# A state-space layer kernel on eight cores: u from normalised x, the convolution's first products on ScalarE, and a new order of calls

### What is the reference?

```python
def mamba_layer(x, p):
    in_w, cw, cb, xp_w, dtw, dtb, a_log, dp, ow, nw = p
    h = rmsnorm(x, nw)                       # x * rsqrt(mean(x*x) + EPS) * w
    xz = jnp.einsum('blh,ch->blc', h, in_w)
    u, z = jnp.split(xz, 2, axis=-1)
    u = jax.nn.silu(causal_conv(u, cw, cb))  # 4 taps for each channel, and a bias
    proj = jnp.einsum('bli,ci->blc', u, xp_w)
    dt_r, Bm, Cm = (proj[..., :R], proj[..., R:R + N], proj[..., R + N:])
    dt = jax.nn.softplus(jnp.einsum('blr,ir->bli', dt_r, dtw) + dtb)
    A = -jnp.exp(a_log)
    y = selective_scan(u, dt, A, Bm, Cm, dp) # h = exp(dt*A)*h + dt*u*B; y = sum(h*C) + u*D
    y = y * jax.nn.silu(z)
    return x + jnp.einsum('bli,hi->blh', y, ow)
```

### What was edited?

u is projected from the normalised x (hn) and no longer from x, so it needs no scaling afterwards: the call scale_u and its copy of the root (rs) go. u stays in PSUM, and the convolution's later taps read it there. The sums of the convolution are in SBUF (cv), and each chunk's first product with the bias is a ScalarE activation (base_taps) ahead of VectorE's nine other taps. The clipped value and its sigmoid are in PSUM. The calls on VectorE, ScalarE and GpSimd come in a new order; TensorE's order stays. set_a_next(s) is called one iteration later with the same layer. The list of semaphore names (u_scaled and rstd_made go, based comes) is left out here.

```diff
...
 UNITS = ST // STATES_PER_UNIT
-TAP_ORDER = tuple((j, back) for back in range(4) for j in range(JC))
+TAP_ORDER = tuple((j, back) for back in range(1, 4) for j in range(JC))
 TAPS = len(TAP_ORDER)
...
     hn = sb(st, "m_hn", [CP, 2, KC, W])
-    us = sb(st, "m_us", [128, JC, W])
-    rs = sb(st, "m_rs", [128, W])
-    eu = sb(st, "m_eu", [128, JW])
     ez = sb(st, "m_ez", [128, JW])
+    cv = sb(st, "m_cv", [128, JC, W])
     u = sb(st, "m_u", [128, 2, JC, W])
...
     def conv(j):
-        return ps[:, CONV_BANK, j * W:(j + 1) * W]
+        return cv[:, j, :]
+
+    def sig_u():
+        return ps[:, CONV_BANK, :JW]

     def three(bank):
...
         act.wait_ge(sem["logged"], s + 1)
-        if s:
-            act.wait_ge(sem["u_scaled"], s)
-        act.activation(rs[:, :], lg[:, :], ACT.Exp, scale=-0.5).then_inc(sem["rstd_made"], 1)
         act.activation(mean_of(), lg[:, :], ACT.Exp, scale=-0.5).then_inc(sem["rstd_placed"], 1)
...
     def scale_x(dve, s):
...
         if s >= 2:
+            dve.wait_ge(sem["u_made"], s - 1)
             dve.wait_ge(sem["z_made"], s - 1)
...
         pe.wait_ge(sem["folded"], s // GROUPS + 1)
-        if s >= GROUPS:
-            pe.wait_ge(sem["added"], s - GROUPS + 1)
+        pe.wait_ge(sem["normed"], s + 1)
         if s:
...
         for j in range(JC):
-            last = in_proj(pe, s, chunk(DT_BANK, j), j * 128, x[:, :, cols(s)])
+            last = in_proj(pe, s, chunk(DT_BANK, j), j * 128, hn[:, s % 2, :, :])
         last.then_inc(sem["u_made"], 1)
...
     def z_proj(pe, s):
...

-    def scale_u(dve, s):
-        if not there(s):
-            return
-        dve.wait_ge(sem["u_made"], s + 1)
-        dve.wait_ge(sem["rstd_made"], s + 1)
-        if s:
-            dve.wait_ge(sem["tapped"], TAPS * s)
-        dve.tensor_tensor(us[:, :, :], three(DT_BANK), bc(rs[:, :].unsqueeze(1), [128, JC, W]), ALU.mult).then_inc(sem["u_scaled"], 1)
-
     def conv_w(s, j, k):
...

+    def base_taps(act, s):
+        if not there(s):
+            return
+        act.wait_ge(sem["u_made"], s + 1)
+        weights_there(act, s)
+        if s:
+            act.wait_ge(sem["u_ready"], s)
+        for j in range(JC):
+            act.activation(conv(j), chunk(DT_BANK, j), ACT.Identity, bias=conv_w(s, j, 4), scale=conv_w(s, j, 3)).then_inc(sem["based"], 1)
+
     def taps(dve, s):
...
             return
-        if s:
-            dve.wait_ge(sem["split4"], s)
-        for i, (j, back) in enumerate(TAP_ORDER):
-            if back:
+        for j, back in TAP_ORDER:
+            if back == 1:
+                dve.wait_ge(sem["based"], JC * (s + 1))
+            if back > 1:
                 dve.wait_ge(sem["tapped"], TAPS * s + TAP_ORDER.index((j, back - 1)) + 1)
-                o = images(conv(j))[:, :, back:]
-                dve.scalar_tensor_tensor(o, images(us[:, j, :])[:, :, :N - back], conv_w(s, j, 3 - back), o,
-                                         ALU.mult, ALU.add).then_inc(sem["tapped"], 1)
-            else:
-                dve.wait_ge(sem["u_scaled"], s + 1)
-                dve.tensor_scalar(conv(j), us[:, j, :], conv_w(s, j, 3), conv_w(s, j, 4), ALU.mult,
-                                  ALU.add).then_inc(sem["tapped"], 1)
+            o = images(conv(j))[:, :, back:]
+            dve.scalar_tensor_tensor(o, images(chunk(DT_BANK, j))[:, :, :N - back], conv_w(s, j, 3 - back), o,
+                                     ALU.mult, ALU.add).then_inc(sem["tapped"], 1)

     def clip_u(dve, s):
...
         dve.wait_ge(sem["tapped"], TAPS * (s + 1))
-        dve.tensor_scalar(eu[:, :], ps[:, CONV_BANK, :JW], -LOG_RANGE, None, ALU.max).then_inc(sem["u_clipped"], 1)
+        dve.tensor_scalar(sig_u(), cv[:, :, :].rearrange("p j t -> p (j t)"), -LOG_RANGE, None, ALU.max).then_inc(sem["u_clipped"], 1)

     def clip_z(dve, s):
...
     def sigmoid(act, out, stepped, before, made):
-        act.activation(out[:, :], out[:, :], ACT.Exp, scale=-1.0).then_inc(stepped, 1)
+        act.activation(out, out, ACT.Exp, scale=-1.0).then_inc(stepped, 1)
         act.wait_ge(stepped, before + 1)
-        act.activation(out[:, :], out[:, :], ACT.Ln, bias=1.0).then_inc(stepped, 1)
+        act.activation(out, out, ACT.Ln, bias=1.0).then_inc(stepped, 1)
         act.wait_ge(stepped, before + 2)
-        act.activation(out[:, :], out[:, :], ACT.Exp, scale=-1.0).then_inc(made, 1)
+        act.activation(out, out, ACT.Exp, scale=-1.0).then_inc(made, 1)

     def exp_u(act, s):
...
         act.wait_ge(sem["u_clipped"], s + 1)
-        sigmoid(act, eu, sem["u_steps"], 2 * s, sem["u_exped"])
+        sigmoid(act, sig_u(), sem["u_steps"], 2 * s, sem["u_exped"])

     def exp_z(act, s):
...
         act.wait_ge(sem["z_clipped"], s + 1)
-        sigmoid(act, ez, sem["z_steps"], 2 * s, sem["z_exped"])
+        sigmoid(act, ez[:, :], sem["z_steps"], 2 * s, sem["z_exped"])

     def silu_u(dve, s):
...
             dve.wait_ge(sem["y_summed"], UNITS * (s - 2) + 1)
-        dve.tensor_tensor(u_of(s).rearrange("p j t -> p (j t)"), eu[:, :], ps[:, CONV_BANK, :JW], ALU.mult).then_inc(sem["u_ready"], 1)
+        dve.tensor_tensor(u_of(s).rearrange("p j t -> p (j t)"), cv[:, :, :].rearrange("p j t -> p (j t)"), sig_u(), ALU.mult).then_inc(sem["u_ready"], 1)

     def silu_z(dve, s):
...
             for s in range(-2, STEPS):
+                read_pool(pool, s + 1, 2)
+                exponents(pool, s + 1, 7)
+                read_pool(pool, s + 1, 3)
+                read_pool(pool, s + 1, 4)
+                read_pool(pool, s + 1, 5)
+                read_pool(pool, s + 1, 6)
                 read_pool(pool, s + 1, 7)
+                exponents(pool, s + 2, 4)
+                exponents(pool, s + 2, 5)
                 read_pool(pool, s + 2, 0)
-                exponents(pool, s + 2, 4)
+                exponents(pool, s + 2, 6)
                 read_pool(pool, s + 2, 1)
-                exponents(pool, s + 2, 5)
-                read_pool(pool, s + 2, 2)
-                read_pool(pool, s + 2, 3)
-                exponents(pool, s + 2, 6)
-                read_pool(pool, s + 2, 4)
-                read_pool(pool, s + 2, 5)
-                exponents(pool, s + 2, 7)
-                read_pool(pool, s + 2, 6)

         @block.tensor
         def _(pe):
...
             act.preload_act_table_set(LOG_EXP_TABLES)
             fold_norm(act, 0)
             set_a(act, 0)
-            for s in range(-1, STEPS + 1):
+            for s in range(0, STEPS + 1):
+                decays(act, s - 1, 5)
+                decays(act, s - 1, 6)
+                square(act, s)
+                copy_rows(act, s - 1, 1)
+                set_a_next(act, s)
+                root(act, s)
+                decays(act, s - 1, 7)
+                unit_decays(act, s - 1, 4)
                 fold_norm_next(act, s)
+                base_taps(act, s)
                 unit_decays(act, s - 1, 5)
-                set_a_next(act, s + 1)
                 unit_decays(act, s - 1, 6)
                 exp_u(act, s)
                 exp_z(act, s)
...
                 decays(act, s, 2)
                 decays(act, s, 3)
                 decays(act, s, 4)
-                decays(act, s, 5)
-                decays(act, s, 6)
-                decays(act, s, 7)
-                square(act, s + 1)
-                copy_rows(act, s, 1)
-                unit_decays(act, s, 4)
-                root(act, s + 1)

         @block.vector
         def _(dve):
             for s in range(-1, STEPS + 1):
-                scan(dve, s - 1, 6)
-                split(dve, s)
-                series_dt(dve, s)
-                soften(dve, s)
-                scan(dve, s - 1, 7)
                 dt_u(dve, s)
                 drive(dve, s, 0)
+                scan(dve, s, 0)
+                silu_z(dve, s)
+                gate(dve, s - 1)
                 drive(dve, s, 1)
-                scan(dve, s, 0)
-                gate(dve, s - 1)
                 drive(dve, s, 2)
                 scan(dve, s, 1)
+                add_out(dve, s - 1)
                 scan(dve, s, 2)
-                add_out(dve, s - 1)
                 drive(dve, s, 3)
+                scale_x(dve, s + 1)
                 drive(dve, s, 4)
                 scan(dve, s, 3)
                 scan(dve, s, 4)
-                scale_u(dve, s + 1)
-                scale_x(dve, s + 1)
                 taps(dve, s + 1)
+                clip_z(dve, s + 1)
                 clip_u(dve, s + 1)
                 drive(dve, s, 5)
-                clip_z(dve, s + 1)
+                drive(dve, s, 6)
+                silu_u(dve, s + 1)
                 scan(dve, s, 5)
-                silu_u(dve, s + 1)
-                drive(dve, s, 6)
-                silu_z(dve, s + 1)
+                scan(dve, s, 6)
                 drive(dve, s, 7)
+                split(dve, s + 1)
+                series_dt(dve, s + 1)
+                soften(dve, s + 1)
+                scan(dve, s, 7)

 with ExitStack() as st:
```

(4 more changed lines are left out.)

### Where does the old version spend its time?

The page is one execution under the profiler, slowest core; times in us unless marked ns, Lnnn a source line. Parts: engine busy times, 40 slices in busy tenths (PEclk is TensorE's granted clock), DMA queues, the critical chain, the costliest instruction groups (busy, mean ns, idle before and its releaser), DMA issues. The chain is left out here.

```text
span 938.1 us, 17513 instructions; the slowest of 8 cores (931.3 to 938.1 us)
## 1 busy us (share of the span) xinstructions
PE 756.2 (81%) x5642; PEld 646.5 (69%) x5642; DVE 697.9 (74%) x1709; ACT 553.7 (59%) x1722; POOL 400.9 (43%) x410
## 2 busy tenths in 40 slices
PE   4745876866859888888888898888888888888856
PEld 3644766755848777777777777777777777777745
DVE  2362322523037999999999999999999999999931
ACT  3142223123346777787777877778767787777721
POOL 1000000010005665666655666656666666556630
PEclk8856866765656999999999999999999999999985
DMA  8404203600000022020220201202012021000010
GB/s 183 98 1 118 71 3 89 182 1 0 1 1 1 1 62 62 1 61 2 62 62 1 61 10 53 62 2 61 25 38 62 1 63 38 24 2 1 1 37 5
DMA packets 17843, 37.70 MB, mean 40 GB/s; under 512 B 4471, under 2 KB 11920, under 8 KB 17528
## 3 DMA queue, kind: packets, MB, share of 16 engines
q1 hardware_dynamic: 17752, 36.59, 14.3%
HBM read 36.47 MB, written 0.11 MB: 39 GB/s over the span
## 5 line engine op out<-in xcount | busy, mean ns | idle before, releaser
L1765 POOL TENSOR_TENSOR m_hid<-m_hid,m_rows 128x432 f32<-128x432 f32 x256 | 280.8, 1102 | 249.8 <-DVE m_hid L1778 162.2
L1778 DVE TENSOR_TENSOR_SCAN m_hid<-m_decay,ps 128x432 f32<-128x432 f32 x256 | 261.0, 1040 | 2.0 <-ACT m_decay L1739 1.2
L1799 PE MATMUL ps<-m_hid,ident 128*128 128x216 f32 x1024 | 243.8, 366 | 2.3 <-POOL m_hid L1765 2.2
L1714 ACT ACTIVATE m_decay<-m_dt,m_a_neg 128x70 f32<-128x70 f32 x768 | 193.8, 340 | 8.7 <-DVE m_dt L1661 8.7
L1799 PEld LDWEIGHTS ps<-m_hid,ident 128*128 128x128 f32 x1024 | 175.7, 193 | 4.1 <-POOL m_hid L1765 3.8
L1756 DVE TENSOR_TENSOR ps<-m_dtu,ps 128x432 f32<-128x432 f32 x256 | 149.0, 605 | 4.4
L1727 POOL TENSOR_TENSOR m_exponent<-m_dt,m_a_neg 128x432 f32<-128x432 f32 x128 | 118.0, 922 | 0.0
L1686 PEld LDWEIGHTS ps<-m_parts,m_pick 96*128 96x128 bf16 x1024 | 50.4, 99 | 73.3 <-issue 70.4
L1686 PE MATMUL ps<-m_parts,m_pick 96*128 96x72 bf16 x1024 | 65.3, 197 | 41.6 <-ACT m_rows L1699 26.1
L1739 ACT ACTIVATE m_decay<-m_exponent 128x420 f32<-128x420 f32 x128 | 69.3, 542 | 32.2 <-POOL m_exponent L1727 32.2
L267 POOL MEMSET at_v<- 72x408 f32 x3 | 1.3, 435 | 145.3 <-POOLq L126 145.3
(11 more groups left out here) (282 smaller groups left out, 1205.0 us busy)
## 6 DMA issues: line engine op xcount, KB each, us to landing
m_w_in<-in_m_w_in SPq DMA_DIRECT2D x16, 576.0 KB
m_w_scan<-in_m_w_scan SPq DMA_DIRECT2D x16, 313.5 KB
m_w_mid<-in_m_w_mid SPq DMA_DIRECT2D x16, 223.5 KB
m_diag_d<-in_m_diag_d SPq DMA_DIRECT2D x16, 192.0 KB
moe_w<-in_moe_w SPq DMA_DIRECT2D x2, 1344.0 KB, 10.8
f_w<-in_f_w SPq DMA_DIRECT2D x4, 576.0 KB, 7.8
m_w_dt<-in_m_w_dt SPq DMA_DIRECT2D x16, 73.5 KB
f_w<-in_f_w SPq DMA_DIRECT2D x2, 384.0 KB
```

The source lines that it names most:

```text
L1714: last = act.activation(images(decay[:, s % 2, n, j, :])[:, :, 1:], images(dt[:, s % 2, j, :])[:, :, 1:], ACT.Exp, scale=a_neg[:, slot(s), ...
L1765: pool.tensor_tensor(mine, mine, spread(rows[:, s % 2, unit, :]), ALU.mult).then_inc(sem["pool_read"], 1)
L1778: dve.tensor_tensor_scan(unit_of(hid, s, unit).rearrange("p n j t -> p (n j t)"), unit_of(decay, s, unit).rearrange("p n j t -> p (n j t)" ...
L1799: last = pe.matmul(ps[:, Y_BANK, :JW], ident[:, :], hid[:, s % 2, n, :, :].rearrange("p j t -> p (j t)"), start=False, stop=unit == SUM_OR ...
```

### How long did it take before?

| | before |
|---|---|
| median of 3 runs | 942.72 us |
| profiled execution, its own time | 939.89 us |
| its span, slowest core (all cores) | 938.1 us (931.3 to 938.1) |
| mean granted TensorE clock of the cores | 0.869 to 0.886 |
| TensorE matmuls busy | 756.2 us (81%) |
| VectorE busy | 697.9 us (74%) |
| ScalarE busy | 553.7 us (59%) |
| GpSimd busy | 400.9 us (43%) |

### Faster or slower?

The edit cost 3.7% of the run time.

The changed kernel takes 976.44 us (median of 4 runs, 975.52 to 979.79) against 942.26 us for the kernel before on the same chip: a ratio of 1.037 (95% interval 1.034 to 1.040), 34 us slower. The forecast was 955 us, 930 to 970. Times told here are medians over all runs of a kernel, while the ratios leave out runs in which the cores of one die ran at a lower clock; without those runs no median moves by more than 0.6 us, but for the one of 1024.37 us (1022.7).

What follows compares the result with a forecast made beforehand. The prediction took VectorE to bound the state-space steps: 33 us leave it, but new waits cancel nearly all of that, and norm folding adds 17 us. With a little gained elsewhere, about 12 us more: 955 us, range 930 to 970.

Steps and rivals of the forecast that it cites:

- VectorE bounds the kernel, so what leaves it counts unless a wait takes its place: 32 state-space steps: VectorE busy in nearly all of 19.3 us, so work removed counts in full without new waits.
- 1.05 us of work a step leave VectorE: VectorE: scaling of u and three first products go, 1.25 us less about 0.2 for normalisation; 33 us in all.
- An ordinary step gains nothing or 0.1 us: Steps without norm folding: new waits of 0.45, 0.25 and 0.3 us use up nearly all of the 1.05 us.
- the chain from add_out to the taps: Root, normalisation, u's projection, three activations: taps start 4.75 us after add_out; VectorE has 4.3 us of calls, waits 0.45.
- For the sigmoid the forecast wrote 0.25 us: VectorE's wait for u's sigmoid, which ends 1.65 us after its clip starts, with 1.3 us of calls between.
- forecast as 0.3: Sum over states, gate and output projection before add_out, with a scan directly following its drive: another 0.3 us of waiting.
- The fold stands in the way, over 1.1 us in 15 steps, 17 us: Every second step: ScalarE's 1.75 us folding of the norm into next-layer weights delays the first products; 17 us more waiting.
- the forecast's 5.9: Steps with norm folding: through base_taps 3.9 us from the root, itself 2.0 us after add_out; VectorE has 2.65 us of work.
- The other side, waits that overlap, near 928 us: Strongest counter-case: waits each some 0.2 us shorter, 22 of 33 us stay, folding costs only 8; faster had chance 0.31.

Runs made afterwards that it cites:

- the one of 1024.37 us: The kernel before, own computation kept, with only the new order of calls on VectorE, ScalarE and GpSimd: 1024.37 us (1022.7 without the lower-clock runs).
- with the fold moved: The changed kernel with ScalarE's folding of the norm into the next layer's weights put behind the first products instead of ahead: 976.56 us, ratio 1.037.

### Why was the prediction wrong?

The main cause of the outcome is a term that the forecast put at nothing without giving a reason: TensorE's clock. Projecting u from the normalised x leaves TensorE idle for 1.03 us in each step while it waits for the root and the normalisation, and in 7 to 9 of a core's 30 full steps the granted clock then falls from 1.00 to 0.50 for about 7 us. Such a step takes 22.13 us instead of 20.21 (with the fold) or 19.57. With two idle products (matrix products that change no result) put into that gap, and nothing else altered, no step falls and the kernel takes 957.62 us instead of 976.44; with the same two products elsewhere in the step it takes 974.51. Filling the gap is worth 18.8 of the 34 us.

The Trainium skill, in "TensorE: Matmul & The Clock Gate", section "A second HAM failure mode: psum-queue depth-cycling", tells of a bf16 kernel, cycling through PSUM banks, whose TensorE is idle for short moments between groups of products, often enough that its clock goes back and forth between the two levels. The traces here agree in this, with one gap of 1.03 us a step and falls in 7 to 9 of 30 steps, and in 10 or 11 with the fold moved.

But the length of the gap is not the whole of it. In the run in which u is projected from the normalised x of the step before, so that it need not wait for the root, TensorE is idle for 1.38 us in a step, ahead of the last of the step's six fills, and only 3 of 240 steps fall. The gap ahead of u's projection is shown to be the cause in this kernel; why one there does what a longer one elsewhere does not is open.

Point by point:

- *VectorE bounds the kernel, so what leaves it counts unless a wait takes its place.* Right for the steps at whole clock. It does not hold in a step with a fall: there the sums and z's projection on TensorE take nearly twice as long (2.67 us for the projection, not 1.46) and hold VectorE up. The forecast took durations of matrix products from the trace before, all at a clock of 1.00, and did not ask whether the change keeps that clock, though it saw that u's projection moves behind the root.
- *1.05 us of work a step leave VectorE.* Right, a little low. (The 1.25 us that it starts from run from the start of the scaling to the start of the other taps.) With the new order alone and the old computation a step takes 20.60 us; with the new computation and u projected from the x of the step before, 19.17 us. Of the 1.43 us between, 1.24 are the four instructions, which follow each other directly in the new order; 0.13 are the root's other exponential, for which VectorE also waited (0.49 against 0.36 us), and 0.14 a shorter sigmoid, now in PSUM; a few later starts take 0.1 back.
- *An ordinary step gains nothing or 0.1 us.* It lost 0.26 us. A mis-sized term is the chain from add_out to the taps: forecast 4.75 us, measured 5.14. Its own parts, 2.0, 0.3, 1.53 and 0.85, add up to 4.68. The root was done after 1.99 us, as forecast, but the three first products took 1.01 us, not 0.85 (402 ns for one, below), and the handovers from engine to engine took another 0.3 us that the sum left out. VectorE waits 0.36 us for the root and 0.29 for the first products, 0.65 in place of 0.45. For the sigmoid the forecast wrote 0.25 us where its figures, 1.65 less 1.3, give 0.35; clip to silu took 1.51 us, and VectorE stood about 0.1 us. With 1.05 us gone and 0.26 lost, the new waits came to 1.3 us, where the forecast had summed 1.0; the last 0.55 us of them, forecast as 0.3, are spread over the other handovers and were not taken apart.
- *The fold stands in the way, over 1.1 us in 15 steps, 17 us.* The mechanism was right, the size was not: 0.64 us, in 14 full steps 9.0 us. With the fold the taps start 5.78 us after add_out, near the forecast's 5.9; but without it they start at 5.14 and not at 4.75, so the difference is smaller. Moving the fold is worth 8.9 us with the clock held and nothing without it (976.56 against 976.44 us), since the clock then falls 10 or 11 times in a core instead of 7 to 9.
- *The other side, waits that overlap, near 928 us.* They did not: even with no wait of the taps at all the kernel took 939.08 us, 2.5 us under the kernel before. The new order by itself, put on the old computation, costs 1.29 us a step at whole clock, almost all that leaves VectorE.

The rows on the two sizes, in the page after (columns as in its groups of instructions: count, busy us, mean ns, idle before):

```profile
L1526 ACT ACTIVATE ps<-ps 128x216 f32<-128x216 f32 x32 | 10.7, 335 | 58.4 <-DVE ps L1517 58.4
...
L1499 ACT ACTIVATE m_cv<-ps,m_w_mid 128x72 f32<-128x72 f32 x96 | 32.1, 402 | 18.4 <-PE ps L1464 18.4
```

The page before:

```profile
L1531 ACT ACTIVATE m_eu<-m_eu 128x216 f32<-128x216 f32 x32 | 12.3, 383 | 58.6 <-DVE m_eu L1522 58.6
```

The sigmoid's first exponential has a mean of 335 ns in PSUM against 383 ns in SBUF before. The Trainium skill, "ScalarE: Activation LUTs", section "Step-by-step: what each stage is for", says that ScalarE writes faster to PSUM than to SBUF; these rows agree, by 48 ns for 216 columns, though here the source moved to PSUM along with the result.

In the order of the runs the 34 us come apart so: 976.44 us as changed; 957.62 with the gap filled (18.8 for the clock); 948.68 with the fold moved too (8.9); and 939.08 with the fold moved, the projection freed from the root and no products added (9.6), which is 2.5 us faster than before.

What stays open is why the clock falls in just these steps: in the changed kernel 42 falls are in the 112 steps with the fold on the eight cores and 24 in the 128 without, both kinds about equally once the fold is moved, though the gap is in all of them. The falls come at nearly even distances, of two or three steps with the fold moved and mostly of four with the two products elsewhere. Nor do the runs separate the gap from how busy TensorE is in the few microseconds around it. The profiled core also reached its first add_out at 315.4 us against 309.2 before, in code that the change does not touch; over the eight cores the range is 303.1 to 315.4 us after and 302.7 to 309.3 before, so this is not put down to the change.

### What carries over to other kernels?

A forecast that moves matrix products behind a new wait needs a term for TensorE's clock: look at how long and where in the step TensorE will stand idle after the change, and do not take the durations of before for granted, even where TensorE is not the bottleneck. Whether a gap lowers the clock has to be measured: here one of 1.03 us did and one of 1.38 us, in another place of the step, hardly ever. If such a gap can't be avoided, products that change nothing, put into the gap itself, are cheap (18.8 us gained here for 0.8 us of TensorE's time in each step); in two other places of the step they brought no clear gain (974.51 against 976.44 us). And work taken off the busiest engine must be weighed against the whole latency of the chain that replaces it: here the new computation saved VectorE 1.43 us a step, and the new order (1.29) and the wait for the root (0.40) took 1.69 back.

### What did the runs show of the hardware?

- With an idle stretch of 1.03 us between the mean and u's projection, in a step in which TensorE is busy for 16.6 of 19.57 us, the granted clock went from 1.00 to 0.50 in 7 to 11 of 30 steps, for about 7 us each time. With 0.22 us idle in its place there was no fall in any of 8 cores.
- With an idle stretch of 1.38 us ahead of the last of the step's six fills, and none ahead of u's projection, TensorE was busy for 16.45 of 19.17 us and 3 of 240 steps fell, each with 1.63 us in that place. With 2.76 us there 11 to 15 of 30 steps fell on each core.
- Filling parts of the idle stretches of 0.60 and 0.71 us elsewhere in the step (0.23 and 0.35 us were left), so that TensorE was busy for 17.34 us, left 7 falls in each core.
- A ScalarE activation of 72 columns from PSUM to SBUF with scale and bias from SBUF took 402 ns; three of them took 1.01 us.
